# Spare rows of their own for the empty slots, a later dest cast, the attention mask as a matmul, and merged routing instructions

### Which function is being tuned?

```python
x = x + _L0_gnn_ref(_layernorm(x), adj, W, a)
x = x + _L0_ffn_ref(_layernorm(x), gate_w, expert_bias, shared_gate_up, shared_down, expert_gate_up, expert_down)
# graph attention
h = einsum('bnf,fo->bno', X, W)
e = leaky_relu(att_self + swapaxes(att_neigh, 1, 2), 0.2)
e = e + NEG * (1.0 - adj)[None, :, :]
out = concatenate([einsum('bij,bjo->bio', softmax(e), h), h])
# experts
affinity = sigmoid(xf @ gate_w.T)
_, sel = top_k(affinity + expert_bias, 3)
gating = sel_aff / (sel_aff.sum(axis=-1, keepdims=True) + 1e-09)
out = swiglu(xf @ shared_gate_up.T) @ shared_down.T + sum_k gating_k * expert_sel_k(xf)
```

### Which lines change?

The output buffer has four spare tiles in place of one, and `C_SPARE` holds their row numbers. A padding row now carries a tag past the end, and the dest instruction takes the minimum of the tag and the spare row of slot u % 4, where it only cast the tag before. The flag that makes a slot wait for those before it is set at an expert's first slot alone, and no longer at every empty one. On VectorE the dest instruction of tile j-1 runs at the end of step j; before, that of tile j+2 ran ahead of `tile_low`. In the routing stage the mask is added on TensorE by one bf16 matmul per group ahead of the leaky relu, with its value divided by the slope, and one VectorE instruction goes. The one-hot rows and the selected positions are each made by one instruction where four were, and the base of an expert's list is added in the last position instruction.

```diff
@@ -69,7 +69,8 @@
 C_MOVE = C_ONE + E
-C_ALL = C_MOVE + E
+C_SPARE = C_MOVE + E
+C_ALL = C_SPARE + IN_FLIGHT
@@ -86,7 +87,8 @@
     c[:, C_TILE:C_TILE + 2] = P * np.arange(2)[None, :] + p[:, None]
-    c[:, C_PAD + TAG] = TOKENS + p
+    c[:, C_PAD + TAG] = TOKENS + IN_FLIGHT * P
+    c[:, C_SPARE:C_SPARE + IN_FLIGHT] = TOKENS + P * np.arange(IN_FLIGHT)[None, :] + p[:, None]
     c[:, C_ONE:C_ONE + E] = 1.0
@@ -139,8 +141,9 @@
         adj_i = sb("adj_i", [P, P], I32)
-        mask = sb("mask", [P, P], F32)
+        mask = sb("mask", [P, P], BF16)
         low_ones = sb("low_ones", [P, 2 * P], BF16)
+        ident_b = sb("ident_b", [P, P], BF16)
         lower, ones = low_ones[:, 0:P], low_ones[:, P:2 * P]
@@ -488,7 +490,7 @@
-                wait_alone(pool, s_pos[3], a + 1)
+                wait_alone(pool, s_pos[2], a + 1)
                 for j in range(GS):
@@ -534,7 +536,7 @@
             for i in range(BUFS):
-                n = P // BUFS
+                n = IN_FLIGHT * P // BUFS
                 pool.dma_start(rows[TOKENS + i * n:TOKENS + (i + 1) * n, :], pad[0:n, 0:D]).then_inc(s_ys[i], 16)
@@ -584,7 +586,7 @@
             def exp_scores(b, p, r):
-                act.wait_ge(s_att[2], b + 1)
+                act.wait_ge(s_att[1], b + 1)
@@ -707,9 +709,10 @@
             nc.vector.tensor_copy(tagbase[:], cs[:, C_TAG:C_TAG + GS])
+            nc.vector.tensor_copy(ident_b[:], ident)
             nc.vector.tensor_scalar(mask[:], adj_i[:], -1.0, 1.0, ALU.mult, ALU.add).then_inc(s_prep, 1)
             dve.wait_ge(s_prep, 1)
-            nc.vector.tensor_scalar(mask[:], mask[:], NEG, None, ALU.mult).then_inc(s_prep, 1)
+            nc.vector.tensor_scalar(mask[:], mask[:], NEG / SLOPE, None, ALU.mult).then_inc(s_prep, 1)
             dve.wait_ge(s_wa, 1)
@@ -734,13 +737,7 @@
                 dve.wait_ge(s_att[0], b + 1)
-                nc.vector.tensor_tensor(att[:], att[:], mask[:].unsqueeze(1).to_broadcast([P, GS, P]),
-                                        ALU.add).then_inc(s_att[1], 1)
-
-            def attention2(b, p, r):
-
-                dve.wait_ge(s_att[1], b + 1)
-                nc.vector.tensor_reduce(nmax[:], att[:], AX_X, ALU.max, negate=True).then_inc(s_att[2], 1)
+                nc.vector.tensor_reduce(nmax[:], att[:], AX_X, ALU.max, negate=True).then_inc(s_att[1], 1)
@@ -857,11 +854,9 @@
                 dve.wait_ge(s_rt[5], a + 1)
-                iota = cs[:, C_IOTA:C_IOTA + E].unsqueeze(1).to_broadcast([P, TOP, E])
-                for j in range(GS):
-                    last = nc.vector.tensor_tensor(onehot[:, j], topf[:, j].unsqueeze(2).to_broadcast([P, TOP, E]),
-                                                   iota, ALU.is_equal)
-                last.then_inc(s_rt[6], 1)
+                iota = cs[:, C_IOTA:C_IOTA + E].unsqueeze(1).unsqueeze(1).to_broadcast([P, GS, TOP, E])
+                nc.vector.tensor_tensor(onehot[:], topf[:].unsqueeze(3).to_broadcast([P, GS, TOP, E]),
+                                        iota, ALU.is_equal).then_inc(s_rt[6], 1)
@@ -901,25 +896,19 @@
                 dve.wait_ge(s_rk, a + 1)
-                nc.vector.tensor_tensor(rankb[:], p_rk.rearrange("p (j e) -> p j e", j=GS),
-                                        cs[:, C_BASE:C_BASE + E].unsqueeze(1).to_broadcast([P, GS, E]),
-                                        ALU.add).then_inc(s_pos[0], 1)
+                rank = p_rk.rearrange("p (j e) -> p j e", j=GS).unsqueeze(2).to_broadcast([P, GS, TOP, E])
+                nc.vector.tensor_tensor(selpos[:], onehot[:], rank, ALU.mult).then_inc(s_pos[0], 1)
                 dve.wait_ge(s_pos[0], a + 1)
-                for j in range(GS):
-                    last = nc.vector.tensor_tensor(selpos[:, j], onehot[:, j],
-                                                   rankb[:, j].unsqueeze(1).to_broadcast([P, TOP, E]), ALU.mult)
-                last.then_inc(s_pos[1], 1)
+                nc.vector.tensor_reduce(posf[:], selpos[:], AX_X, ALU.add).then_inc(s_pos[1], 1)
             def positions2(a, p, r):
+
                 dve.wait_ge(s_pos[1], a + 1)
-                nc.vector.tensor_reduce(posf[:], selpos[:], AX_X, ALU.add).then_inc(s_pos[2], 1)
-
-            def positions3(a, p, r):
-
-                dve.wait_ge(s_pos[2], a + 1)
-                nc.vector.tensor_copy(pos[p][:], posf[:].rearrange("p j k -> p (j k)")).then_inc(s_pos[3], 1)
+                nc.vector.scalar_tensor_tensor(pos[p][:], topf[:].rearrange("p j k -> p (j k)"), float(REGION),
+                                               posf[:].rearrange("p j k -> p (j k)"), ALU.mult,
+                                               ALU.add).then_inc(s_pos[2], 1)
@@ -928,13 +917,13 @@
-            stages(dve, (1, add_graph0), (2, attention0), (3, newton1(0)), (2, attention1), (3, newton1(1)),
-                   (1, add_graph1), (3, newton1(2)), (3, newton1(3)), (2, attention2), (1, add_graph2), (4, stats1_0),
+            stages(dve, (1, add_graph0), (2, attention0), (3, newton1(0)), (3, newton1(1)),
+                   (1, add_graph1), (3, newton1(2)), (3, newton1(3)), (2, attention1), (1, add_graph2), (4, stats1_0),
                    (1, add_graph3), (0, route0), (4, stats1_1), (0, route1), (4, stats1_2), (0, route2),
                    (1, newton2(3)), (0, positions0), (4, split_shared), (0, route11), (0, positions1), (0, route12),
-                   (0, positions2), (0, positions3), by_four=(route10, route12, positions3))
+                   (0, positions2), by_four=(route10, route12, positions2))
@@ -969,11 +958,10 @@
             nc.vector.tensor_scalar(ej[:, 6], ej[:, 0], float(E - RING), None, ALU.is_le)
-            nc.vector.tensor_scalar(ej[:, 7], ej[:, 0], float(E), None, ALU.is_equal)
             nc.vector.tensor_scalar(tv[:, 0], ej[:, 0], float(E - 1), None, ALU.min).then_inc(s_tb, 1)
             nc.vector.scalar_tensor_tensor(ej[:, 5], ej[:, 2], float(P), ej[:, 4], ALU.mult, ALU.add)
-            nc.vector.tensor_tensor(tv[:, 4], ej[:, 3], ej[:, 7], ALU.max)
+            nc.vector.tensor_copy(tv[:, 4], ej[:, 3])
             nc.vector.tensor_tensor(tv[:, 2], ej[:, 3], ej[:, 6], ALU.mult).then_inc(s_tb, 1)
@@ -994,7 +982,9 @@
                 wait(dve, s_ys[u], 16 * (r - TILES // BUFS + 1))
-                nc.vector.tensor_copy(dest[u][:], xl[u][:, TAG:GATE]).then_inc(s_dest, 1)
+                spare = C_SPARE + u % IN_FLIGHT
+                nc.vector.tensor_scalar(dest[u][:], xl[u][:, TAG:GATE], cs[:, spare:spare + 1], None,
+                                        ALU.min).then_inc(s_dest, 1)
@@ -1038,9 +1028,10 @@
                     weights_in(j + 2, (u + 2) % 8)
-                    take_dest(*moved(j, u, r, 2))
                 if kind(j, in_b, 2):
                     tile_low(j + 2, (u + 2) % 8)
+                if kind(j, in_b, -1) == "list":
+                    take_dest(*moved(j, u, r, -1))
@@ -1059,11 +1050,13 @@
                 wait(pe, s_pT, b)
+                nc.tensor.matmul(p_n.rearrange("p (j n) -> p j n", j=GS), ident_b[:],
+                                 mask[:].unsqueeze(1).to_broadcast([P, GS, P]), start=True, stop=False)
                 for j in range(GS):
                     dst = p_n[:, j * P:(j + 1) * P]
-                    nc.tensor.matmul(dst, hsb[:, p, j, O + 1:O + 2].to_broadcast([P, P]), ident, start=True, stop=False)
+                    nc.tensor.matmul(dst, hsb[:, p, j, O + 1:O + 2].to_broadcast([P, P]), ident, start=False, stop=False)
                     last = nc.tensor.matmul(dst, ident, hsb[:, p, j, O:O + 1].to_broadcast([P, P]),
-                                            start=False, stop=True)
+                                            start=False, stop=j == GS - 1)
                 last.then_inc(s_nb, 1)
@@ -1250,7 +1243,7 @@
     aps = [nc.dram_tensor(k, v.shape, mybir.dt.from_np(v.dtype), kind="ExternalInput").ap() for k, v in arrays.items()]
-    out = nc.dram_tensor("out_0", (TILES + 1, P, D), F32, kind="ExternalOutput").ap()
+    out = nc.dram_tensor("out_0", (TILES + IN_FLIGHT, P, D), F32, kind="ExternalOutput").ap()
     build(nc, *aps, out)
     return r.results[0]["out_0"][:TILES]
```

More of the change, by code:

```diff
@@ L167, in build @@
         newly = sb("newly", [P, E], F32)
-        rankb = sb("rankb", [P, GS, E], F32)
         posf = sb("posf", [P, GS, TOP], F32)
@@ L250, in build @@
         s_slope = sem("scores_sloped")
-        s_att = [sem(f"attention_step{i}") for i in range(3)]
+        s_att = [sem(f"attention_step{i}") for i in range(2)]
         s_exp = sem("prob_ready")
@@ L264, in build @@
         s_rk = sem("ranks")
-        s_pos = [sem(f"position_step{i}") for i in range(4)]
+        s_pos = [sem(f"position_step{i}") for i in range(3)]
         s_scat = [sem(f"scattered{i}") for i in range(X2_BUFS)]
@@ L1136, in _ @@
             pe.wait_ge(s_rt[12], GROUPS)
-            pe.wait_ge(s_pos[3], GROUPS)
+            pe.wait_ge(s_pos[2], GROUPS)
```

### Where does the old version spend its time?

One profiled execution on the slowest core, in us unless ns is written; L12 is line 12 of the kernel. 1 busy time (PEld: TensorE's weight loads), 2 busy tenths in 40 slices (PEclk: granted clock), 3 DMA queues, 4 the chain that ended last, 5 costly groups with the idle time before them and its releaser, 6 DMA issues.

```text
span 1098.1 us, 27155 instructions
## 1 busy us (share of the span) xinstructions
PE 910.9 (83%) x5663; PEld 799.3 (73%) x5664; DVE 629.5 (57%) x2274; ACT 559.5 (51%) x1571; POOL 561.1 (51%) x445
## 2 busy tenths in 40 slices
PE   2568777567543999999999999999999987989990
PEld 2457666556532888888888888888888876877880
DVE  3379877788843555655555555555555543535550
ACT  3467766567521555554555555555555543444550
POOL 2117888877777000000566666656656633727552
PEclk9886777778755999999999999999999999999996
DMA  7836757576537674112666666776666678756652
GB/s 258 285 140 234 264 204 246 184 265 227 202 108 179 231 252 145 48 52 89 116 109 105 105 107 109 162 160 109 109 104 105 107 194 236 113 130 105 101 76 25
DMA packets 91582, 167.37 MB, mean 152 GB/s; under 512 B 12688, under 2 KB 76944, under 8 KB 87440
## 3 DMA queue, kind: packets, MB, share of 16 engines
q0 software_dynamic: 41728, 62.65, 31.6%
q1 hardware_dynamic: 48656, 103.10, 28.0%
q10 hardware_dynamic: 1152, 1.12, 0.5%
HBM read 76.66 MB, written 90.16 MB: 152 GB/s over the span
## 4 chain that ended last, share of the span: by engine, by line
PE 58%; POOL 16%; DMA 12%; issue 8%; DVE 3%; POOLq 1%; ACTq 1%; ACT 1%; DVEq 0%
PE bank L1174 16%; PE bank L1176 16%; PE bank L1175 16%; POOL lists L495 14%; DMA out<-ysb,dest 8%; PE bank L1192 5%; PE bank L1156 5%; DMA X<-in_x 4%; POOL X L504 2%; ACTq L377 0%; DVE st L813 0%; POOLq L511 0%; PE bank L1128 0%; ACTq L378 0%; PE bank L1143 0%
## 5 line engine op out<-in xcount | busy, mean ns | idle before, releaser
L531 POOL DMA_INDIRECT out<-ysb,dest x208 | 323.5, 1555 | 408.1 <-DVE dest L997 297.6
L664 ACT ACTIVATE hTh<-bank 128x256 fp32r<-128x256 f32 x272 | 104.6, 385 | 293.7 <-PE bank L1192 293.7
L495 POOL DMA_INDIRECT lists<-ring,pos x192 | 202.0, 1052 | 74.1 <-issue 55.8
L1174 PE MATMUL bank<-ring,xTh 128*128 x416 | 183.1, 440 | 18.4 <-DVE xTl L1001 18.4
L1007 DVE TENSOR_TENSOR hTl<-bank,hTh 128x256 fp32r<-128x256 f32 x272 | 115.4, 424 | 93.5 <-ACT hTh L664 92.6
L1176 PE MATMUL bank<-ring,xTh 128*128 x416 | 165.8, 399 | 0.0
L1175 PE MATMUL bank<-ring,xTl 128*128 x416 | 165.0, 397 | 0.0
L997 DVE CAST dest<-xl 128x1 int32<-128x1 f32 x208 | 32.0, 154 | 214.3 <-issue 171.7
L1174 PE MATMUL bank<-ring,hTh 128*128 x416 | 135.1, 325 | 0.3 <-DVE hTl L1007 0.3
L659 ACT ACTIVATE xTh<-bank 128x256 fp32r<-128x256 f32 x272 | 104.8, 385 | 58.1 <-PE bank L1156 58.1
L1001 DVE TENSOR_TENSOR xTl<-bank,xTh 128x256 fp32r<-128x256 f32 x272 | 114.9, 422 | 12.2 <-ACT xTh L659 12.2
(11 more groups left out here) (148 smaller groups left out, 1811.4 us busy)
## 6 DMA issues: line engine op xcount, KB each, us to landing
xl<-lists SPq DMA_DIRECT2D x208, 136.5 KB, 2.5
split_w<-ring SPq DMA_DIRECT2D x16, 1536.0 KB, 6.7
ring<-split_w SPq DMA_DIRECT2D x16, 1536.0 KB
ring<-in_weights SPq DMA_DIRECT2D x17, 768.0 KB, 8.7
X<-in_x POOLq DMA_DIRECT2D x16, 512.0 KB, 4.9
out<-X SPq DMA_DIRECT2D x64, 128.0 KB, 1.7
out<-ysb,dest POOLq DMA_INDIRECT x208, 3.8
lists<-ring,pos POOLq DMA_INDIRECT x192
```

The lines of the kernel that those rows point to most:

```text
L495: nc.gpsimd.indirect_dma_start(out=lists, out_offset=bass.IndirectOffsetOnAxis(ap=pos[p][:, i:i + 1], axis=0), in_=x2[p][:, j, :], in_offs ...
L531: nc.gpsimd.indirect_dma_start(out=rows, out_offset=bass.IndirectOffsetOnAxis(ap=dest[u][:, 0:1], axis=0), in_=ysb[u][:], in_offset=None, ...
L664: nc.scalar.activation(hTh[:, u % 2].rearrange("p k t -> p (k t)"), p_hT[u % 2][:, 0:FF], ACT.Copy).then_inc(s_hh, 1)
L1174: nc.tensor.matmul(dst, xh, wh, start=first, stop=False)
```

### How fast was the old version?

| what | value |
|---|---|
| median of 3 runs | 1102.75 us (1099.2 to 1102.94) |
| profiled execution, its own time | 1099.85 us |
| its span | 1098.1 us |
| TensorE busy | 910.9 us (83%) |
| VectorE busy | 629.5 us (57%) |
| ScalarE busy | 559.5 us (51%) |
| GpSimd busy | 561.1 us (51%) |
| the chain that ended last | PE 58%, POOL 16%, DMA 12%, issue 8%, DVE 3% |

### Did it help?

Faster: a run takes 2.9% less time than it did.

The changed kernel took 1069.83 us (median of 3 runs, 1062.06 to 1072.0) against 1102.75 us. The ratio is 0.9709, with a 95% interval of 0.9678 to 0.974, so 28.7 to 35.5 us were gained. The profiled execution took 1069.83 us and its span fell from 1098.1 to 1068.1 us, by 30.0 us.

What follows compares the result with a forecast made beforehand. The prediction took GpSimd to bound the end and the routing stage, and TensorE, with waits for landings, the list stage. 1102.75 - 11.7 - 11 - 1.5 = 1078.5 us, 8 times in 10 between 1069 and 1090.

Steps and rivals of the forecast that it cites:

- The stall of the cast: List stage, 870 to 1000 us: the later cast for an older landing gives TensorE 7.6 us more slack, gaining 11 of 18.4 us.
- The end: Last additions: with separate spare rows, six gaps shrink from 26.90 us to TensorE's pace, 15.2 us, so 11.7 us go.
- The routing stage: Routing stage: GpSimd paces, so lighter VectorE work saves only latency, and merged instructions shorten the last group's chain; 1.5 us in all.
- the slower side: Routing groups: each of 16 lengthens by 2 us as scatters stretch while VectorE works; list stage stays held; 1123 us, slower 0.03.
- The rival's other half: Routing stage, in the slower case: merged four-dimensional broadcasts or the added matmul lengthen each of 16 groups by 2 us; slower 0.03.

### Why was the prediction right, and where it was wrong?

The change took the median from 1102.75 to 1069.83 us, by 32.9 us, and the profiled span by 30.0 us, where 24.2 us were predicted. The median lies 0.8 us above the lower edge of the range of 1069 to 1090 us. So the number was inside by little: two of the three terms of the sum were too small, and one was nearly right by luck.

The main cause of the outcome is that the dest cast asks for an older landing. VectorE casts a slot's row numbers into `dest`, and the cast waits until the addition to `out` that last used that buffer has landed. It stood ahead of instructions that TensorE needs, and now the cast is that of the tile three slots back, whose landing is older. With the cast moved to that tile and to the end of the step, and nothing else changed, the kernel took 1083.75 us against 1098.39 us, and the time from TensorE's first to its last slot of the list stage fell from 554.3 to 539.4 us; with the whole change it is 539.0 us. The second part is the end: with the spare rows and the missing flag alone, the time from TensorE's last slot to the last addition fell from 20.5 to 10.0 us, and with the whole change it is 10.1 us. The third is the routing stage: from GpSimd's first to its last scatter into the lists it takes 267.4 us where it took 273.2 us, 5.8 us less. The three stretches add up: 14.9, 10.5 and 5.9 us alone, 15.3, 10.4 and 5.8 us together. The ratios of the parts alone give more, 16.3 + 17.2 + 6.2 = 39.7 us against 32.1 us for the whole, with intervals of 3 to 5 us on each side of each; the medians give 36.3 us against 32.9 us. So it is not shown that the parts get in each other's way.

*The stall of the cast (predicted 11 us, measured 15.3).* The mechanism was right: VectorE waited 40.8 us for landings ahead of work that TensorE needed, and TensorE waited 18.4 us for it. The mis-sized term is the share that three more slots would catch. I took it for a buffer that is soon used up, and it caught everything: with the move alone TensorE's wait for xTl was gone, and with the whole change VectorE's wait for landings was 1.0 us in one time. Against that stand new waits of 4.8 us for list tiles and 1.5 us of issue, so 12.1 us of the 15.3 are waits. The other 3.2 us are busy time of TensorE: in this stretch it was busy for 535.9 us with 3316 matmuls before and for 532.8 us with 3317 after. Part of that may be the clock. Before, three of the 10 us windows between 900 and 990 us had a mean granted clock of 0.83, now there is one of 0.73 and one of 0.93. As an estimate from these figures, 5.1 us of full clock were missing before and 3.4 us after, so the clock accounts for at most 1.7 us; the rest stays open.

*Order or slot.* The prediction named both, that the cast comes behind `tile_low` (which makes the low part `xTl`) and that it asks for an older landing. The second carries the gain. With the cast behind `tile_low` but for the same tile the kernel took 1095.57 us, a gain of 2.4 us (-0.2 to 5.1), and 16.2 us of TensorE's waits stood before the transposes of `hid` instead. With the cast for the older tile but still ahead of `tile_low` it took 1084.44 us, a gain of 14.1 us (8.7 to 19.6).

*The end (predicted 11.7 us, measured 10.4).* The size was nearly right by luck, for two wrong reasons that cancelled. The prediction let all six gaps between the last additions, 26.9 us together, shrink to TensorE's pace of 2.54 us. Two of them did not shrink, 4.57 and 4.53 us after the change; and the four others shrank further, to 1.87 us, because GpSimd was behind TensorE and worked off its backlog. The flag that makes a slot wait was set at all six before, and the change took it from four. Of the two that keep it, one is the first slot of the last expert. The other is the first empty slot, where the test for a first slot is true as well, though it writes to spare rows of its own like the other empty ones. As an estimate from these gaps (4.53 - 1.87), some 2.7 us are still to be had there; it was not tried.

*The routing stage (predicted 1.5 us, measured 5.8).* This step failed. The prediction reasoned that GpSimd paces the stage, so that less work on VectorE is worth only latency. GpSimd does pace it, but VectorE lengthens a tenth of its scatters: 20 of the 192 took longer than 1.1 us before, and every one of them starts while VectorE is inside an instruction with two operands in SBUF. Twelve start under the long subtraction of the weights (1.75 us), eight under the mask addition (0.69 us). In the trace of before one under the subtraction takes 2.07 us instead of 0.96, and one that starts 0.1 us behind the start of the mask addition takes 1.43 us (timelines of GpSimd and VectorE):

```profile
234.43 2.07 POOL L495 DMA_INDIRECT lists<-ring,pos  x1 [0.30 <-issue]
...
256.32 1.43 POOL L495 DMA_INDIRECT lists<-ring,pos  x1 [0.30 <-issue]
```

```profile
233.91 1.75 DVE L722 TENSOR_TENSOR ring<-ring 128x1536 fp32r<-128x1536 f32 x1
...
256.22 0.69 DVE L737 TENSOR_TENSOR ring<-ring,mask 128x512 f32<-128x512 f32 x1
```

Each of the two ends 0.84 us behind the VectorE instruction (236.50 against 235.66, 257.75 against 256.91), and all 20 end 0.83 to 0.87 us behind theirs. The Trainium skill says in "SBUF — State Buffer", section "Who interferes with whom", that a VectorE instruction with two SBUF inputs contends with a GpSimd instruction that reads SBUF, and that the one that comes second stands still until the other is done; the trace agrees, with those 0.83 to 0.87 us. Where both start nearly together the scatter is not held: one of 0.96 us at 239.33 started beside a mask addition at 239.31. With the mask alone on TensorE the eight scatters under it were short, the scatters' busy time fell from 202.0 to 198.6 us, and the time from the first to the last scatter from 273.2 to 269.8 us. With the merged instructions as well these are 196.2 and 267.3 us. They took no scatter out from under the subtraction: the twelve are still there, but they start 0.70 us behind its start in the mean where it was 0.47 us before, and take 22.6 us together instead of 25.4. The prediction had this mechanism in its sentence on the slower side, where VectorE's work stretches the scatters, but it did not use it for the gain. The rival's other half, that merged four-dimensional broadcasts would stretch them more, fell: the stage is 2.5 us shorter with them. Why the scatters start later under the subtraction with the merged instructions was not tried apart.

### What carries over to other kernels?

A wait for something far away (a landed DMA) that stands in the program of an engine on the path should ask for the oldest event that is still safe. Moving it behind the next instruction helps little, because it then blocks the one after; moving it to an older slot frees the engine. When a queue of serialized work at the end is freed in part, count which gaps the flag really owns (a test for the first of a group may hold for the first leftover too), and take the queue's own pace with a backlog, not that of the engine that feeds it. An engine that is off the path still costs time if its instructions hold something that the pacing engine needs, so compare the longest and the shortest of the pacing engine's instructions, and look at what the neighbour was doing when each long one began, before the neighbour's work is called free.

### What did the runs show of the hardware?

An indirect scatter of GpSimd takes 0.96 us undisturbed and up to 2.48 us beside VectorE; 20 of 192 were longer than 1.1 us, 17 us in all above the undisturbed time, and the change took away 6 us of that. All 20 began inside a VectorE instruction with two operands in SBUF and ended 0.83 to 0.87 us behind its end.

An addition to `out` in HBM landed 3.8 us after its issue in the median and 8.9 us at worst in the kernel before, 3.9 and 7.5 us after. The addition that took 8.9 us was issued at 908.17 us, just before a reload of expert weights at 908.89. GpSimd's three waits above 7 us before an addition end at 900.7, 918.9 and 971.1 us, in or just behind 10 us windows with such reloads (283, 259 and 230 GB/s, against 54 to 123 in the windows without). The Trainium skill gives in "DMA: Bandwidth & Descriptors", section "Latency and other measured facts", 0.2 us for an HBM access on average and 2 us under high load. The trace agrees in the direction, with 3.8 us in the median and 8.9 us beside a reload for the whole way from issue to landing; no run here isolates the load.

The time at which the first scatter starts, behind the first loads of X, varied from 76.8 to 83.0 us between eight profiles, without any relation to what was changed.
